# Four waits of GpSimd inside each group of the attention pass

**Profiler page.** One profiled execution on the slowest core, in us unless ns is written; L12 is line 12 of the kernel. 1 busy time (PEld: TensorE's weight loads), 2 busy tenths in 40 slices (PEclk: granted clock), 3 DMA queues, 4 the chain that ended last, 5 costly groups with the idle time before them and its releaser, 6 DMA issues. The chain is left out here.

```text
span 5525.2 us, 95059 instructions
## 1 busy us (share of the span) xinstructions
PE 4153.4 (75%) x26265; PEld 3290.7 (60%) x26265; DVE 2819.8 (51%) x8881; ACT 2320.0 (42%) x5530; POOL 3828.7 (69%) x3904
## 2 busy tenths in 40 slices
PE   3399997377778777877757777777777777579995
PEld 2167665355656666666646666666666666446664
DVE  7898665444344433443355555555555555542225
ACT  2545554212222222222356666666666666231003
POOL 0267776677777777777467777777777777477774
PEclk7599998699999999999856666666666666589998
DMA  1134444222222222222233233333333333165452
GB/s 59 43 134 151 165 155 139 69 58 57 59 58 58 59 58 59 58 58 57 50 77 86 78 84 80 80 85 78 86 78 86 78 84 80 37 217 177 168 174 67
DMA packets 357095, 495.29 MB, mean 90 GB/s; under 512 B 198005, under 2 KB 256838, under 8 KB 345798
## 3 DMA queue, kind: packets, MB, share of 16 engines
q0 software_dynamic: 122368, 254.08, 16.7%
q1 hardware_dynamic: 232046, 237.13, 13.8%
q10 hardware_dynamic: 2400, 0.57, 0.1%
HBM read 400.97 MB, written 90.25 MB: 89 GB/s over the span
## 5 line engine op out<-in xcount | busy, mean ns | idle before, releaser
L3513 POOL DMA_INDIRECT rows_l<-table,idx_l x1568 | 1486.3, 948 | 511.6 <-issue 476.3
L3023 POOL DMA_INDIRECT rows_l<-table,idx_l x1344 | 1274.9, 949 | 432.0 <-issue 409.6
L1654 POOL DMA_INDIRECT rows_l<-table,row_idx x896 | 950.7, 1061 | 302.2 <-issue 271.6
L3790 PE MATMUL banks_l<-wrow_l,hot_l 128*128 128x136 f32 x3136 | 779.8, 426 | 263.1 <-ACT hot_l L3874 261.7
L3790 PEld LDWEIGHTS banks_l<-wrow_l,hot_l 128*128 128x128 f32 x3136 | 708.0, 321 | 363.9 <-issue 185.2
L3243 PE MATMUL ps_l<-hoty_l,rows_l 128*128 128x144 f32 x2688 | 509.3, 317 | 406.3 <-DMA rows_l<-table,idx_l 364.7
L3243 PEld LDWEIGHTS ps_l<-hoty_l,rows_l 128*128 128x128 f32 x2688 | 400.3, 201 | 660.5 <-DMA rows_l<-table,idx_l 567.9
L3055 ACT COPY agg_l<-ps_l 128x432 f32<-128x432 f32 (+1 forms) x504 | 243.8, 484 | 795.6 <-PE ps_l L3243 771.1
L3854 ACT ACTIVATE apart_l<-iota,rel_s_l 128x128 bf16<-128x128 f32 x1568 | 497.4, 387 | 10.1
L1909 PE MATMUL pa_l<-pieces_l,x_nodes 128*128 128x384 bf16 x2254 | 430.1, 328 | 2.2 <-ACT x_nodes L1703 1.2
L3259 PE MATMUL pm_l<-w_mix,agg_l 128*128 128x128 f32 x3024 | 425.0, 303 | 0.0
(11 more groups left out here) (604 smaller groups left out, 7311.9 us busy)
## 6 DMA issues: line engine op xcount, KB each, us to landing
eT_l<-in_edges_laid SPq DMA_DIRECT2D x196, 256.0 KB
rows_l<-table,idx_l POOLq DMA_INDIRECT x2912, 2.5
counts_table<-x_nodes SPq DMA_DIRECT2D x22, 1568.0 KB
x_nodes<-counts_table SPq DMA_DIRECT2D x22, 1568.0 KB
counts_table<-h_nodes SPq DMA_DIRECT2D x21, 1568.0 KB
h_nodes<-counts_table SPq DMA_DIRECT2D x21, 1568.0 KB
rows_l<-table,row_idx POOLq DMA_INDIRECT x896
table<-h_nodes SPq DMA_DIRECT2D x21, 448.0 KB
```

The source lines that it names most:

```text
L1654: pool.indirect_dma_start(out=rows[:, slot, j, :], out_offset=None, in_=table, in_offset=bass.IndirectOffsetOnAxis(ap=what[:, j:j + 1], ax ...
L3023: pool.indirect_dma_start(out=rows[:, u, j, :], out_offset=None, in_=table, in_offset=bass.IndirectOffsetOnAxis(ap=idx[:, u, j:j + 1], axi ...
L3513: pool.indirect_dma_start(out=rows[:, u, j, :], out_offset=None, in_=table, in_offset=bass.IndirectOffsetOnAxis(ap=idx[:, u, j:j + 1], axi ...
L3790: last = nc.tensor.matmul(p_sum[:, 0:WROW], hot[:, s, j, :], wrow[:, s, j, :], start=(j == 0), stop=(j == J - 1))
```

**Old kernel.**

| what | value |
|---|---|
| time, median of 3 runs | 5514.2 us (5510.48 to 5515.62) |
| the profiled execution: its time, its span | 5527.28 us, 5525.2 us |
| whole span, busy: PE, DVE, ACT, POOL | 75%, 51%, 42%, 69% |
| 4000 to 4500 us, inside the pass, busy: PE, DVE, ACT, POOL | 377.17, 277.31, 319.99, 378.34 us |
| the same stretch: granted TensorE clock, DMA share | 0.63, 0.31 |
| the gathers of the pass: first and last start | 2784.3, 4747.4 us |

**Computes.**

```python
h = (node_features @ W_node.T).reshape(num_nodes, H, HD)      # H = 4, HD = 32
e = (edge_features @ W_edge.T).reshape(num_edges, H, HD)
src, tgt = (edge_indices[0], edge_indices[1])
h_src = h[src]
h_tgt = h[tgt]
att_in = jnp.concatenate([h_src, h_tgt, e], axis=-1)
att = jnp.sum(att_in * a, axis=-1)
att = jnp.where(att > 0, att, 0.2 * att)
m = jnp.maximum(jax.ops.segment_max(att, tgt, num_segments=num_nodes), 0.0)
ex = jnp.exp(att - m[tgt])
...
w = ex / denom[tgt]
h_prime = jax.ops.segment_sum(w[:, :, None] * h_src, tgt, num_segments=num_nodes)
```

**Change tried.** Inside the loop over a group's eight gathers GpSimd waits four times: ahead of the third gather (j = 2) for the scores of the preceding group, ahead of the fifth (j = 4) for that group's turned ends, ahead of the seventh (j = 6) for its turned carries, and ahead of the eighth (j = 7) for the scores of the group itself. After each wait it raises a semaphore that nothing else reads.

```diff
@@ -3450,6 +3450,7 @@
         gate_loaded = sems("gate_loaded", U)
+        paced = sem("paced")
         group_begun = sem("group_begun")
@@ -3510,6 +3511,18 @@
                         pool.wait_ge(weighed[u], START + t)
                         pool.sem_inc(group_begun, 1)
                         for j in range(J):
+                            if j == J // 4:
+                                pool.wait_ge(scored[(u - 1) % U], START + t + (1 if u else 0))
+                                pool.sem_inc(paced, 1)
+                            if j == J // 2:
+                                pool.wait_ge(ends_turned, START + t * U + u)
+                                pool.sem_inc(paced, 1)
+                            if j == 3 * J // 4:
+                                pool.wait_ge(carries_turned, START + t * U + u)
+                                pool.sem_inc(paced, 1)
+                            if j == J - 1:
+                                pool.wait_ge(scored[u], START + t + 1)
+                                pool.sem_inc(paced, 1)
                             pool.indirect_dma_start(
                                 out=rows[:, u, j, :], out_offset=None, in_=table,
                                 in_offset=bass.IndirectOffsetOnAxis(ap=idx[:, u, j:j + 1], axis=0),
```

**Forecast.** The prediction took GpSimd's gathers, without spare time in the ordered attention pass, to set the pace. It added 15 us for the start and 40 us for the fourth wait to 5514, giving 5568 us, range 5530 to 5640.

**After the run.** The kernel now needs 1.1% more time.

With the four waits the kernel takes 5576.55 us (median of 6 runs, 5569.29 to 5578.61) against 5513.83 us before (6 runs, 5510.48 to 5515.62): a ratio of 1.0111 with a 95% interval of 1.0098 to 1.0124, so 62.7 us slower. The profiled executions span 5574.9 and 5525.2 us.

The account below looks back on a forecast made before the run.

Parts of the forecast that it names:

- The direction: Whole kernel: slower given 0.91, within 0.2% 0.06, faster 0.03.
- time lost by GpSimd isn't won back: Ordered attention pass: GpSimd has no spare time, so whatever it loses in a wait can't be won back.
- The start: First two groups of the pass: 11.6 us of hold at the first's eighth gather, about 3 us more in the second.
- the first three waits are met in the middle of the pass: Third, fifth and seventh gathers: what they wait for was claimed to come well before them.
- The fourth wait: Eighth gather, own scores: held about 0.3 to 0.5 us when late; estimated 140 groups x 0.3 us = 40 us.
- every group at the lower clock is late: Granted clock 0.63 was read as some 70% of the stretch at the lower level, where the scores are late.

**Why the prediction was right.**

The direction and the size held: 5568 us with 5530 to 5640 was forecast (its terms, 5514 + 15 + 40, make 5569), 5576.55 measured. The main cause of the 62.7 us lost is that GpSimd, which issues gathers without a pause for the whole pass (8 x 1.25 = 10.0 us a group), is held by the fourth wait, for the group's own scores. With that wait alone the kernel took 5576.7 us, with the other three alone 5529.0, and with all four but the last asking for the preceding group's scores 5529.2. So 47 of the 63 us come with the demand for the own scores (41 of them are read as gaps between gathers below), and about 16 us (interval some 10 to 21) come with any of these sets of waits, at the start.

- That time lost by GpSimd isn't won back: right. With a single wait ahead of the pass, which made the first gather about 22 us late, the kernel took 24.7 us more and the gathers then ran without a gap.
- The start, forecast at 15 us: the trace shows 12.4 us in the first group and 1.9 us in the second. With the first three waits alone other gathers wait there (8.6 and 5.7 us), and the sum is the same 14.3 us, as the second group then waits for the first group's scores and turned ends.
- That the first three waits are met in the middle of the pass: right but for 1.5 us in six groups, where the seventh gather waited for the turned carries. With these three waits alone there is a single hold there, of 0.37 us at a fifth gather.
- The fourth wait, forecast at 140 groups x 0.3 = 40 us: mis-sized in both factors. It held 63 groups, for 0.41 us on average, 26.1 us. It was taken that every group at the lower clock is late. But with all four waits and the last asking for the preceding group's scores, so with nothing held in the middle of the pass, the own scores end after the eighth gather's start in only 26 of the 194 groups behind the first two. A gather that waits starts 0.79 us after the scores end, not at once, so scores must end that much ahead for the wait to be free; in that kernel 78 groups lack it, by 0.51 us on average, 39.8 us together. That this is the forecast 40 is luck: fewer groups, each late by more. The demand itself then lowers it to the 26.1 us, because a hold also moves the following gathers back against their scores: after the hold of 1.18 us at 4000.68 the next eight groups' eighth gathers ran free.
- Missed altogether: 13.5 us in 16 gaps at the second gather of every twelfth group, which the profile puts down to GpSimd's issue. They come with the wait for the own scores (14.0 us with that wait alone) and are absent without it. They need no hold: where scores ended 1.07 us ahead of the eighth gather and nothing was held, the second gather after it was still 0.61 us late. 26.1 + 13.5 + 1.5 is 41.1 us, so the forecast 40 us was met by luck, by two errors that cancel.

The Trainium skill says on its page "Perfetto Trace Analysis", section "DMA Instruction — SWDGE (GPSIMD)", that the profiler ends such an instruction when its last descriptor is written, not when the data has moved. The trace agrees: a gather lasts 0.94 us, and the add that waits for the group's eighth one starts 2.58 us after that gather's start.

What stays open: what makes the issue slow at every twelfth group, and the some 7 us by which the medians differ beyond the 55 us read as gaps. In its profile the kernel with the four waits begins the pass 3.4 to 6.7 us later than other kernels with the same work ahead of it, and its gathers take some 3 us more beyond the holds; whether that belongs to the change isn't shown.

**What to carry to other kernels.**

Before a wait is put on the engine that sets the pace, set the end of what it waits for against the start of what it holds, with the release time (here 0.79 us) taken off. Three or four waits to a group that were met before that cost nothing measurable here in the middle of the pass (5529.0 and 5529.2 us), but a wait for the own scores that was met only just in time still cost 0.6 to 0.9 us in every twelfth group. A buffer lead that looks idle at the start of a pass can be worth its full length if the engine that built it sets the pace: here 22 us of lead were worth 24.7 us. And a wait that closes a loop (rows, add, next scores, gather, rows) has to be costed as a loop, with the other engines' clock as part of it: with the wait for the own scores one gather earlier most groups took 11.6 us in place of 10.0, and the kernel took 5875.1 us.

**What the runs showed of the hardware.**

- A gap at every 96th gather, by count and not by time: 16 gaps of 0.9 to 1.2 us in place of 0.30, at the same groups in the kernel with four waits and in that with the fourth alone, which issue different numbers of instructions. In all 32 the gather starts 4.17 or 4.18 us after the scores that were waited for end. With the wait one gather earlier it starts 4.62 or 4.63 us after them, the gaps in the same groups are 0.39 to 0.41 us, and in the kernels without a wait for the own scores there are none. That fits a slower issue that GpSimd hides while its issue runs ahead, and that counts from the release of a wait where it was stopped; what is slower there wasn't tested.
- Holding every group cost TensorE its clock: the granted clock was 0.50 from 4000 to 4500 us with the wait one gather earlier, against 0.64 with the four waits, which hold a third of the groups, and 0.63 with none. TensorE issued 2031 matmuls in that stretch in place of 2344 and was busy for 380.93 us in place of 364.82, and the next scores came 7.0 us after VectorE's add in place of 6.6 (medians). The Trainium skill's page "TensorE: Matmul & The Clock Gate", section "HAM oscillation — how this bites in real kernels", tells of a kernel in which the wait for a DMA in every tile sends TensorE back to half its clock; the 0.50 here agrees.
